# One-hot rows and columns for four groups at a time in a graph layer's counting stage

## What was changed

The one-hot rows of a quad are made by one instruction and its columns by another, instead of two each. Three slots of a quad replace six of a duo, in the same memory. TensorE waits once for each quad. The last quad has two groups.

```diff
-HOT_SLOTS = 6
+QUAD_CHUNKS = 4 * (256 // 128)
+HOT_SLOTS = 3
...
-        hot_row = hot_row_flat[:, :].rearrange("p (q c r) -> p q c r", q=HOT_SLOTS, c=2 * WCHUNKS)
-        hot_col = hot_col_flat[:, :].rearrange("p (q c r) -> p q c r", q=HOT_SLOTS, c=2 * WCHUNKS)
+        hot_row = hot_row_flat[:, :].rearrange("p (q c r) -> p q c r", q=HOT_SLOTS, c=QUAD_CHUNKS)
+        hot_col = hot_col_flat[:, :].rearrange("p (q c r) -> p q c r", q=HOT_SLOTS, c=QUAD_CHUNKS)
...
+                pe.wait_ge(hot_done, m + 1)
                 for g in quad_groups(m):
-                    duo = g // 2
-                    pe.wait_ge(hot_done, duo + 1)
                     for c in range(WCHUNKS):
-                        at = WCHUNKS * (g % 2) + c
+                        at = WCHUNKS * (g % 4) + c
                         ins = pe.matmul(p_A[m % 2][0:HOT_ROWS, PART * (g % 4):PART * (g % 4 + 1)],
-                                        hot_row[:, duo % HOT_SLOTS, at, :], hot_col[:, duo % HOT_SLOTS, at, 0:PART],
+                                        hot_row[:, m % HOT_SLOTS, at, :], hot_col[:, m % HOT_SLOTS, at, 0:PART],
...
-            def one_hots(duo):
-                q = duo % HOT_SLOTS
-                if duo >= HOT_SLOTS:
-                    dve.wait_ge(counts_made, (duo - HOT_SLOTS) // 2 + 1)
-                keys = key_col[:, :, 2 * duo:2 * duo + 2, :, :].rearrange("p k g c t -> p k (g c) t")
+            def one_hots(m):
+                q, groups = m % HOT_SLOTS, quad_groups(m)
+                chunks = WCHUNKS * len(groups)
+                if m >= HOT_SLOTS:
+                    dve.wait_ge(counts_made, m - HOT_SLOTS + 1)
+                keys = key_col[:, :, groups.start:groups.stop, :, :].rearrange("p k g c t -> p k (g c) t")
                 for hot, n, kind in ((hot_row, HOT_ROWS, 0), (hot_col, HOT_COLS, 1)):
-                    shape = [128, 2 * WCHUNKS, n // 2, 2]
-                    ins = dve.tensor_tensor(hot[:, q, :, :].rearrange("p c (r t) -> p c r t", t=2),
+                    shape = [128, chunks, n // 2, 2]
+                    ins = dve.tensor_tensor(hot[:, q, 0:chunks, :].rearrange("p c (r t) -> p c r t", t=2),
...
-                    for n in range(min(2 * BEFORE[t + 1], DUOS - duo)):
-                        one_hots(duo)
-                        duo += 1
+                    for _ in range(BEFORE[t + 1]):
+                        one_hots(m)
+                        m += 1
...
-                    for _ in range(2 * AFTER[t + 1]):
-                        one_hots(duo)
-                        duo += 1
+                    for _ in range(AFTER[t + 1]):
+                        one_hots(m)
+                        m += 1
```

More of the change, by code:

```diff
@@ L23 @@
 GROUPS = TILES * PER_TILE
-DUOS = GROUPS // 2
 QUADS = -(-GROUPS // 4)
 QUAD_COLS = 4 * PART
-HOT_SLOTS = 6
+QUAD_CHUNKS = 4 * (256 // 128)
+HOT_SLOTS = 3
 STAGE_SLOTS = 4
@@ L124, in gnn_ffn @@
         key_col = sb("key_col", [128, 2, GROUPS, WCHUNKS, 2], f16)
-        hot_row_flat = sb("hot_row", [128, HOT_SLOTS * 2 * WCHUNKS * HOT_ROWS], f16)
-        hot_col_flat = sb("hot_col", [128, HOT_SLOTS * 2 * WCHUNKS * HOT_COLS], f16)
-        hot_row = hot_row_flat[:, :].rearrange("p (q c r) -> p q c r", q=HOT_SLOTS, c=2 * WCHUNKS)
-        hot_col = hot_col_flat[:, :].rearrange("p (q c r) -> p q c r", q=HOT_SLOTS, c=2 * WCHUNKS)
+        hot_row_flat = sb("hot_row", [128, HOT_SLOTS * QUAD_CHUNKS * HOT_ROWS], f16)
+        hot_col_flat = sb("hot_col", [128, HOT_SLOTS * QUAD_CHUNKS * HOT_COLS], f16)
+        hot_row = hot_row_flat[:, :].rearrange("p (q c r) -> p q c r", q=HOT_SLOTS, c=QUAD_CHUNKS)
+        hot_col = hot_col_flat[:, :].rearrange("p (q c r) -> p q c r", q=HOT_SLOTS, c=QUAD_CHUNKS)
         count_stage = sb("count_stage", [HOT_ROWS, STAGE_SLOTS, QUAD_COLS], f16)
@@ L936, in _ @@
             edge_keys()
-            for duo in range(4):
-                one_hots(duo)
+            for m in range(2):
+                one_hots(m)
             stats_x(3)
-            duo = 4
+            m = 2
             for t in range(1, TILES):
@@ L972, in _ @@
                         sum_counts(b)
-            assert duo == DUOS
+            assert m == QUADS
             dve.wait_ge(missed_done, 1)
```

## What the kernel has to compute

```python
h = layernorm(x)
msg = h[dst] @ W_neigh.T + b_neigh
neigh = segment_sum(msg, src, num_segments=n) / max(deg, 1)
out = relu(h @ W_self.T + b_self + neigh)
x = x + layernorm(h + out) * gamma + beta
x = x + routed_ffn(layernorm(x))          # softmax, top 2 of 64, capacity 512
```

## Baseline

| | before |
|---|---|
| time, median of 3 runs | 193.25 us (193.23 to 193.52) |
| time of the profiled execution | 194.86 us |
| its span | 192.8 us |
| PE busy | 175.0 us (91%) |
| VectorE (DVE) busy | 159.0 us (82%) |
| the 110 comparisons (L908) | 55 x 487 ns for rows, 55 x 487 ns for columns |
| chain of waits, by engine | DVE 44%, PE 32%, DMA 6%, issue 6%, ACT 5%, POOL 3% |
| chain of waits, line 908 | 20% of the span |

### Profiler output for the unedited kernel

One profiled execution on the slowest core, in us unless ns is written; L12 is line 12 of the kernel. 1 busy time (PEld: TensorE's weight loads), 2 busy tenths in 40 slices (PEclk: granted clock), 3 DMA queues, 4 the chain that ended last, 5 costly groups with the idle time before them and its releaser, 6 DMA issues.

```text
span 192.8 us, 3410 instructions
## 1 busy us (share of the span) xinstructions
PE 175.0 (91%) x1184; PEld 122.8 (64%) x1184; DVE 159.0 (82%) x428; ACT 83.1 (43%) x168; POOL 49.0 (25%) x91
## 2 busy tenths in 40 slices
PE   5999978999997999499999999999999999998970
PEld 3656646676775676366666666778676776775940
DVE  4687999999999999999806764897689589988882
ACT  3644253456343344243301324383287258378610
POOL 5570444042241407500000223111130321250000
PEclk9999999999999999999996999999999999999998
DMA  4956971525453443463520000000010110103033
GB/s 161 325 187 213 364 223 25 111 55 119 112 116 65 112 91 77 95 116 56 103 66 0 0 5 0 0 0 3 0 53 0 57 53 2 58 0 106 3 106 106
DMA packets 21564, 16.13 MB, mean 84 GB/s; under 512 B 15383, under 2 KB 16145, under 8 KB 21546
## 3 DMA queue, kind: packets, MB, share of 16 engines
q1 hardware_dynamic: 21342, 15.66, 30.3%
q0 software_dynamic: 96, 0.23, 0.4%
q10 hardware_dynamic: 108, 0.01, 0.0%
HBM read 10.02 MB, written 5.86 MB: 82 GB/s over the span
## 4 chain that ended last, share of the span: by engine, by line
DVE 44%; PE 32%; issue 6%; DMA 6%; ACT 5%; POOL 3%; SPq 1%; DVEq 1%; ACTq 0%
DVE hot_col L908 10%; DVE hot_row L908 10%; PE p_A L534 5%; PE p_S L695 4%; PE p_S L696 4%; DVE stats L822 3%; DMA wn_raw<-in_w_neigh_t 3%; PE p_G L695 2%; PE p_G L696 2%; DVE h_all L816 2%; DVE hT L819 2%; DVE g_lo L819 2%; POOL rstd L371 2%; DMA counts<-count_stage 2%; DVE wn_raw L819 2%
## 5 line engine op out<-in xcount | busy, mean ns | idle before, releaser
L908 DVE TENSOR_TENSOR hot_col<-places,key_col 128x504 f16<-128x504 f16 x55 | 26.8, 487 | 0.0
L908 DVE TENSOR_TENSOR hot_row<-places,key_col 128x480 f16<-128x480 f16 x55 | 26.8, 487 | 0.0
L370 POOL TENSOR_SCALAR ve<-squares 125x1 f32<-125x1 f32 x20 | 4.9, 246 | 73.1 <-ACT wn_hi L464 54.2
L594 PE MATMUL p_A<-hot_col,hot_row 128*120 128x125 f16 x220 | 17.8, 221 | 5.3 <-DVE hot_col L908 4.5
L594 PEld LDWEIGHTS p_A<-hot_col,hot_row 128*120 128x120 f16 x220 | 15.9, 133 | 9.8 <-issue 4.4
L695 PE MATMUL p_S<-g_hi,adj 125*125 125x512 f16 x50 | 20.0, 400 | 0.0
L696 PE MATMUL p_S<-g_lo,adj 125*125 125x512 f16 x50 | 20.0, 400 | 0.0
L695 PE MATMUL p_G<-g_hi,adj 125*125 125x512 f16 x50 | 19.1, 381 | 0.4 <-DMA adj<-counts 0.4
L696 PE MATMUL p_G<-g_lo,adj 125*125 125x512 f16 x50 | 19.0, 379 | 0.0
L422 ACT ACTIVATE count_stage<-p_A 120x500 f16<-120x500 f32 (+1 forms) x28 | 15.7, 578 | 6.5 <-PE p_A L594 6.2
L464 ACT ACTIVATE wn_hi<-wn_raw,neg_mean 125x512 f32<-125x512 f32 x10 | 7.2, 720 | 24.3 <-DVE neg_mean L816 24.3
(11 more groups left out here) (176 smaller groups left out, 427.4 us busy)
## 6 DMA issues: line engine op xcount, KB each, us to landing
counts<-count_stage SPq DMA_DIRECT2D x27, 117.2 KB, 3.6
adj<-counts SPq DMA_DIRECT2D x10, 312.5 KB, 3.8
x_all<-in_x SPq DMA_DIRECT2D x10, 256.0 KB, 6.9
result<-s_all SPq DMA_DIRECT2D x10, 224.0 KB
wn_raw<-in_w_neigh_t SPq DMA_DIRECT2D x4, 256.0 KB, 4.2
ws_raw<-in_w_self_t SPq DMA_DIRECT2D x4, 256.0 KB, 5.7
w_raw<-in_w_t SPq DMA_DIRECT2D x2, 512.0 KB, 7.8
result<-s_all SPq DMA_DIRECT2D x10, 26.0 KB
```

Source lines behind the costliest of these rows:

```text
L594: ins = pe.matmul(p_A[m % 2][0:HOT_ROWS, PART * (g % 4):PART * (g % 4 + 1)], hot_row[:, duo % HOT_SLOTS, at, :], hot_col[:, duo % HOT_SLOT ...
L908: ins = dve.tensor_tensor(hot[:, q, :, :].rearrange("p c (r t) -> p c r t", t=2), places[:, 0:n].rearrange("p (r t) -> p r t", t=2).unsque ...
```

## A guess before measuring

VectorE was taken to bound the first stage until 85.28 us; 50 fewer instructions save 3.5 to 4.5 us, less 0.2 to 0.3 us on TensorE, net about 3.4: 193.25 - 3.4 = 189.8 us, range 188.9 to 191.4.

## On the chip

The kernel now needs 1.7% less time.

The changed kernel takes 190.51 us (median of 20 runs, 188.75 to 193.45); the kernel before, beside it, 193.32 us (20 runs, 192.59 to 194.37). The ratio is 0.983, with a 95% interval of 0.980 to 0.985, that is 3.4 us less (2.9 to 3.8). The ratio leaves out five slow executions of the changed kernel (191.62 to 193.45 us; four of them show a mean granted TensorE clock of 0.970 to 0.979, the other sixteen executions 0.983 to 0.986) and none of the kernel before, which is why it gives 3.4 us where the medians are 2.8 us apart. The profiled execution took 190.8 us, its span is 189.0 us against 192.8.

The account below looks back on a forecast made before the run.

Parts of the forecast that it names:

- The mechanism: First stage, VectorE's gapless chain: merging saves only an instruction's fixed cost, 50 instructions fewer up to the transposes, 3.5 to 4.5 us.
- The cost of one instruction: VectorE comparisons: fixed cost whatever the length, estimated at 0.07 to 0.09 us from g_lo and w_lo.
- Eight products left instead of four: TensorE before the transposes: waits for a whole quad, then runs eight products, about 0.2 to 0.3 us more.
- No new wait for slots: One-hot slots: three quad slots are released by the same counts as the six before, so no new wait.
- TensorE not yet the bound: From 80.66 to 85.28 us TensorE still waits for one-hots, so it isn't yet the bound there.
- what lies behind the last counts: Staging, the counts' round trip through DRAM and the second stage: the change doesn't touch them.
- The way to the other side: VectorE: longer comparison costs two short ones, last transposes a quarter to half a microsecond later, 193.6 us; slower given 0.04.

Follow-up runs that it names:

- second trace before: The kernel before, unchanged, run and traced once more: 193.47 us (10 runs), ratio 1.001 to its own runs beside it.

## Review

### Why the prediction was right, and which of its terms were not

**The mechanism was right, and it is the main cause.** The prediction said that VectorE bounds the first stage, and that merging saves only what an instruction costs whatever its length. It does: each comparison saved gave back 0.07 us, and the 50 saved up to where TensorE takes over the chain 3.5 us. The measured gain is 3.4 us, as some 0.7 us more and 0.8 us less, told below, nearly cancel. With the comparisons of every quad (four groups) cut in two again, and everything else left as changed, the kernel took 193.45 us where the kernel before took 194.06 us beside it, a ratio of 0.997 (0.994 to 1.001): the gain was gone. The stretch of VectorE from its first comparison to `g_lo` of tile 7 (`g_lo` is an operation that stands once in each tile) was 58.38 us before, 54.14 us after and 58.39 us with the quads cut. So the quad slots and TensorE's single wait, which that kernel kept, gave no gain that the runs can tell from noise. With eight comparisons for every quad it took 199.80 us.

**The cost of one instruction: 0.07 us, the lower end of the 0.07 to 0.09 estimated.** The estimate came from another operation at 512 and 1,024 elements. A quad took 1.16 us with two comparisons, 1.30 with four and 1.58 with eight, so 0.07 us an instruction, and from the first comparison to `g_lo` of tile 7 6.32 us for 92 instructions, 0.069 us each. Fifty instructions are then 3.5 us. The Trainium skill, in "Perfetto Trace Analysis", section "Optimizing Scalar/DVE Operations", gives about 60 ns of access overhead for a VectorE instruction on SBUF and says that grouping helps where the engine is saturated. The traces agree in kind and show a little more, 69 ns.

**Eight products left instead of four: right.** The prediction set 0.2 to 0.3 us against the gain, because TensorE waits for a whole quad and then has eight products to run where four were left. VectorE's last comparison that TensorE waits for, and the next one, whose start is taken as its end, before and after:

```profile
84.54 0.41 DVE L908 TENSOR_TENSOR hot_col<-places,key_col 128x504 f16<-128x504 f16 x1
84.87 0.40 DVE L908 TENSOR_TENSOR hot_row<-places,key_col 128x480 f16<-128x480 f16 x1
...
79.66 0.67 DVE L908 TENSOR_TENSOR hot_col<-places,key_col 128x1008 f16<-128x1008 f16 x1
80.25 0.64 DVE L908 TENSOR_TENSOR hot_row<-places,key_col 128x960 f16<-128x960 f16 x1
```

From there to TensorE's transposes it was 0.41 us before (84.87 to 85.28) and 0.70 us after (80.25 to 80.95): 0.29 us.

**No new wait for slots, and TensorE not yet the bound: right.** In the changed kernel VectorE was busy 61.2 of the 61.5 us from the first comparison to `g_lo` of tile 8. TensorE still waited 2.05 us for one group of counts, 2.44 us before.

**Two terms were left out, of opposite sign.** First, the prediction took every comparison's cost from undisturbed ones. GpSimd adds to `x_all` in the same stage, ten times, and a comparison that begins while such an addition runs takes longer, mostly by 1.07 us. Three additions run on end; three comparisons were stopped there before, and only two once there were fewer. With the comparisons of that one quad cut in two in the changed kernel, the distance between two successive `g_lo` around it grew by 1.21 us; with those of a quad away from the additions cut instead, by 0.15 us. So one spared stop was worth about 1.07 us, of which 0.35 us came back at once, as the third addition then met the normalisation `h_all`. The gain on VectorE was 4.24 us up to that point: 3.2 us of instructions and 1.07 us of this.

Second, it took what lies behind the last counts as untouched. The last counts' write to DRAM and read-back took 6.75 us instead of 6.23, so 0.52 us was lost there. Four traces, two of the changed kernel and two of it with a single quad cut, lie at 6.75 to 7.77 us, and four of kernels with four or eight comparisons for each quad at 6.20 to 6.60 us, so it may belong to the change; that isn't shown, and by what way was not found.

The sum of the two traces, from the first comparison on: VectorE ends the last awaited quad 4.16 us earlier, less 0.29 us in the last products, less 0.52 us in the round trip, gives 3.35 us (3.34 at the end), and the ratio says 3.4 us (2.9 to 3.8). That the predicted 3.4 us was met so closely is partly luck, as the two missing terms, some 0.7 us saved and 0.5 us lost, nearly cancel. That the range was met is not: without both terms the sum is 3.5 - 0.29 = 3.2 us. The terms as the prediction stated them, 3.5 to 4.5 less 0.2 to 0.3, gave 3.2 to 4.3 us, of which it took a value near the lower end without saying why. The median, 190.51 us, lies 0.7 us above the 189.8 us predicted, and within the range; by the medians alone the gain is 2.8 us.

**The way to the other side did not come about.** The prediction's rival was that a comparison of twice the length, with its repeated operands, costs as much as two short ones. A quad cost 1.16 us, not 1.30.

### What to carry to other kernels

Where an engine bounds a stage without a gap, merging its short instructions is worth the fixed cost times the number saved up to the point where another engine takes over the chain, less what the coarser release adds there; both can be read from the distances of starts at two sizes. Look at the instructions of a group that are longer than their median before multiplying a mean: here the mean of 487 ns hid a plain 0.40 us and stops of 0.70 to 1.08 us. When instructions are merged beside another engine's work that stops them, the number of stops can change as well, and a plain test is to cut only the one instruction that meets it, and another that does not.

### What the runs showed of the hardware that was not expected

A fp16 VectorE comparison that begins just behind the start of a GpSimd addition from SBUF to SBUF (1.27 to 1.44 us in the trace before) takes about 1.07 us longer whatever its length: 1.49 instead of 0.41 us with 504 elements, 1.74 instead of 0.67 us with 1,008. One pair in the trace before:

```profile
31.66 1.38 POOL L366 TENSOR_TENSOR x_all<-x_all,bet 125x512 f32<-125x512 f32 x1
...
31.83 1.47 DVE L908 TENSOR_TENSOR hot_row<-places,key_col 128x480 f16<-128x480 f16 x1
```

The comparison ended 0.26 us behind the addition (33.30 against 33.04 us). One that began later, 0.43 us behind the start of an addition, took 1.10 us, 0.70 longer than plain. In the changed kernel the operation `g_lo`, with one operand from PSUM, ran its 0.68 us beside such an addition unhindered. The Trainium skill, in "SBUF — State Buffer", section "Who interferes with whom", describes an exclusive lock on a pair of ports that the two engines share, where the one that issues first holds it for its whole instruction and the other is blocked. The trace agrees: where an addition's own start is seen, the stopped operation started 0.1 to 0.4 us behind it and, in the trace before, ended 0.25 to 0.29 us behind its end.

TensorE's clock falls to 1.2 GHz, half of its 2.4, for some microseconds around the middle of the program, and where it falls is not fixed. In the first trace before it fell behind the round trip of the counts (written to DRAM and read back), in the kernel with every quad cut in two behind TensorE's wait for the comparisons stopped by the additions. The stretches of the kernel before (us, busy time of PE, PEld, DVE, ACT, POOL, then the granted clock, DMA share, GB/s):

```profile
103.00:105.00 2.00, 2.00 (x6) 1.05 (x5) 1.90 (x5) 0.32 (x1) 0.00 (x0) 0.50 0.00 0
```

and of the kernel with every quad cut in two:

```profile
80.00:82.00 2.00, 2.00 (x6) 1.06 (x5) 2.00 (x5) 0.07 (x1) 1.07 (x1) 0.50 0.29 60
...
103.00:105.00 2.00, 2.00 (x11) 1.22 (x9) 1.90 (x5) 0.46 (x1) 0.00 (x0) 1.00 0.00 0
```

TensorE had waited 2.80 us for comparisons before its clock fell in the kernel with every quad cut in two, and 2.44 us in the first trace before, where it did not fall there; in the second trace before it did. The Trainium skill, in "TensorE: Matmul & The Clock Gate", Part 1, says of the start of a kernel that the place of the change varies from run to run; the two traces of the kernel before show it in the middle of one. With every quad cut in two and the fall in the first stage, the transposes came 1.24 us behind the awaited quad (83.53 to 84.77) instead of the changed kernel's 0.70, but the second stage, from the counts' landing to the end, took 92.1 us instead of 93.2. With eight comparisons for a quad the clock fell in the first stage too (0.50 at 86 to 88 us) and not behind the round trip, the second stage took 92.1 us, and so 7.2 us more at the last counts were 6.0 us more at the end. An early fall doesn't always spare the later one: with only the quad beside the additions cut in two it fell in both places, and the second stage took 93.4 us.
